# Transformer block on eight cores: the FFN's up product as three fp32r passes, fewer products on zeros at the start, output weights centred earlier, part of the logits earlier

**Trace summary.** The page is one execution under the profiler, slowest core; times in us unless marked ns, Lnnn a source line. Parts: engine busy times, 40 slices in busy tenths (PEclk is TensorE's granted clock), DMA queues, the critical chain, the costliest instruction groups (busy, mean ns, idle before and its releaser), DMA issues.

```text
span 127.8 us, 1875 instructions; the slowest of 8 cores (122.8 to 127.8 us)
## 1 busy us (share of the span) xinstructions
PE 114.8 (90%) x512; PEld 88.7 (69%) x512; DVE 45.3 (35%) x117; ACT 32.4 (25%) x75; POOL 30.8 (24%) x45
## 2 busy tenths in 40 slices
PE   5969897799995599999999999999998999999960
PEld 1448375577773467888778878799986797777740
DVE  0003787498404001001742202466044405642242
ACT  3002730126023021143112425132271006622000
POOL 4009928097930200005150200061000200000011
PEclk9999888758888555788888888888888578888887
DMA  0999998899200000000000000000000000000002
GB/s 10 217 281 328 326 321 221 215 332 397 96 0 3 3 0 5 0 0 0 0 0 0 0 0 5 0 0 3 0 5 0 0 0 0 0 0 5 0 0 82
DMA packets 2128, 9.11 MB, mean 71 GB/s; under 512 B 253, under 2 KB 663, under 8 KB 1431
## 3 DMA queue, kind: packets, MB, share of 16 engines
q1 hardware_dynamic: 1911, 8.42, 21.2%
q10 hardware_dynamic: 208, 0.58, 2.1%
HBM read 8.74 MB, written 0.26 MB: 70 GB/s over the span
## 4 chain that ended last, share of the span: by engine, by line
PE 78%; DMA 5%; DVE 5%; issue 4%; POOL 2%; ACT 2%; POOLq 1%; DVEq 0%; ACTq 0%
PE D L912 15%; PE U L901 12%; DMA x<-d_x 5%; PE M L1107 5%; PE M L901 4%; PE D L1032 4%; PE T L1107 4%; PE M L957 3%; PE M L1010 3%; PE T L821 3%; PE M L834 3%; PE U L1032 2%; PE T L1032 2%; PE M L965 2%; PE D L857 2%
## 5 line engine op out<-in xcount | busy, mean ns | idle before, releaser
L398 POOL TENSOR_TENSOR rstd<-mv,mhalf 128x2 f32<-128x2 f32 (+1 forms) x9 | 6.4, 707 | 63.9 <-DVE mv L647 63.9
L912 PE MATMUL D<-dn_w,r 128*128 128x256 f32 x64 | 21.1, 468 | 0.2 <-ACT r L524 0.2
L912 PEld LDWEIGHTS D<-dn_w,r 128*128 128x128 f32 x64 | 14.5, 235 | 3.5 <-issue 1.1
L901 PE MATMUL U<-x1T,up_w 128*128 128x256 f32 x44 | 15.8, 501 | 0.7 <-DVE x1T L597 0.7
L901 PEld LDWEIGHTS U<-x1T,up_w 128*128 128x128 f32 x44 | 10.4, 246 | 3.3 <-issue 0.9
L524 ACT ACTIVATE r<-U,cols 128x256 f32<-128x256 f32 x11 | 5.2, 475 | 17.5 <-PE U L901 17.5
L828 PE MATMUL U<-zeros 128*128 128x512 bf16 x26 | 7.8, 457 | 1.5 <-DVE zeros L591 1.5
L1107 PE MATMUL M<-mdn,hb 128*128 128x256 f32 x20 | 7.3, 460 | 0.0
L1107 PE MATMUL T<-mdn,hb 128*128 128x256 f32 x20 | 6.8, 437 | 0.0
L623 DVE SCALAR_TENSOR_TENSOR stage<-stage 128x512 f32<-128x512 int32 x8 | 6.7, 853 | 0.0
L410 POOL TENSOR_TENSOR stack<-late,stack 48x512 fp32r<-48x512 f32 (+2 forms) x5 | 6.3, 1264 | 0.3
(11 more groups left out here) (184 smaller groups left out, 182.4 us busy)
## 6 DMA issues: line engine op xcount, KB each, us to landing
stage<-d_q SPq DMA_DIRECT2D x3, 1024.0 KB, 14.5
mup<-d_moe_up SPq DMA_DIRECT2D x1, 1280.0 KB, 24.6
mdn<-d_moe_dn SPq DMA_DIRECT2D x1, 1280.0 KB, 27.3
stage<-d_q SPq DMA_DIRECT2D x2, 512.0 KB, 9.5
l<-d_l SPq DMA_DIRECT2D x1, 520.0 KB, 20.9
x<-d_x SPq DMA_DIRECT2D x2, 256.0 KB, 7.2
late<-d_lora ACTq DMA_DIRECT2D x1, 480.0 KB, 6.8
rows<-d_rows SPq DMA_DIRECT2D x1, 256.0 KB, 19.6
```

What stands on the lines that cost most here:

```text
L398: g.tensor_tensor(rstd[n][:, at], mv[n][:, at, 1], mhalf[:, 0:at.stop - at.start], ALU.pow).then_inc(ln_r[n], 1)
L901: op = mm(u_bank(n), up_w[:, t, k * P:(k + 1) * P], x1T[:, t, half(h)], start=t == 0, stop=t == DT - 1, skip_group_check=True)
L912: return mm(presum(2, 2 * h + c), rbuf[n % RING][:, tok(c)], dn_w[:, k, :], start=k == 0 and (c == 0 or h == 1), stop=k == HT - 1, skip_gr ...
```

**Starting point.**

- time, median of 3 runs: 129.66 us (128.93 to 130.43)
- the profiled execution's own time: 129.31 us
- span of its slowest core (8 cores: 122.8 to 127.8): 127.8 us
- PE busy (matmul): 114.8 us, 90%
- DVE / ACT / POOL busy: 45.3 / 32.4 / 30.8 us
- chain that ended last, by engine: PE 78%, DMA 5%, DVE 5%, issue 4%
- PE L901 (FFN up), 64 records: 22.0 us busy
- PE L912 (FFN down), 64 records: 21.1 us busy
- PE L828 (products on zeros), 26 records: 7.8 us busy

**Computes.**

```python
energy = einsum('bci,bcj->bij', x, x); out = einsum('bcj,bij->bci', x, softmax(energy))   # layer 1
w_up = dequant4bit(w_up_q, w_up_scale).T                                                  # layer 2, H = 1024
y1 = x1 @ w_up + b_up + x1 @ w_up_lora_a @ w_up_lora_b
x2 = relu(y1)
y2 = x2 @ w_down + b_down + x2 @ w_down_lora_a @ w_down_lora_b
# layer 3: token shift with a gate, layernorm, k and v, a scan over the tokens, output = states @ W_output
# layer 4: top-2 of 8 experts (H = 128) by softmax of x @ gate_w, plus a shared expert (H = 256), GELU
```

**Patch.** The up weights and x1 transposed are each split into a high part (rounded to fp32r) and a low part (the rest), and an up step becomes six fp32r products in place of two fp32 ones: high by high, high by low, low by high, for each of two halves of D. For this each up fold gets two more steps: ScalarE copies the sum from PSUM into the high part (hi.n), VectorE subtracts it from the sum into the low part (lo.n), and the sum itself now stays in PSUM. The copy of x1 transposed out of PSUM becomes two steps too, ScalarE's and then VectorE's, for every tile. add.1 now stands behind x1T.1 on VectorE. The first stretch of products on zeros has 6 in place of 18. wo_mean moves from behind up.6 to behind up.0 on ScalarE, wo_centre ahead of gate_consts on GpSimd. The logits' part that needs x2 alone moves ahead of resid.4; the part that needs the scan's states stays. The buffers of the last layer (hb) now lie in the space of the codes.

```diff
@@ -42,27 +42,27 @@
 
 PLAN = {
     "pe": """
-    warm.18 energy.0 energy.1 energy.2 energy.3 xT.0 xT.1 xT.2 xT.3 warm.6 PT.0 PT.1 warm.2 attn.0 attn.1 lora.0 lora.1 attn.2 attn.3
+    warm.6 energy.0 energy.1 energy.2 energy.3 xT.0 xT.1 xT.2 xT.3 warm.6 PT.0 PT.1 warm.2 attn.0 attn.1 lora.0 lora.1 attn.2 attn.3
     lora.2 lora.3 x1T.0 x1T.1 up.0 up.1 up.2 lora.4 up.3 down.0 down.1 lora.5 up.4 up.5 down.2 down.3 x1T.2 lora.6 up.6 wo_turn up.7
     down.4 lora.7 down.5 x1T.3 compose.0 down.6 compose.1 down.7
     up.8 up.9 centre y2T.0 y2T.1 down.8 up.10 shift.1 shift.0 down.9 up.11 down.10 up.12 y3T.1 y3T.0 down.11 x2T.1 kv.0 up.13 down.12 rbc.0
     up.14 down.13 up.15 down_last.0 down_last.1
-    h.0.0 y2T.2 y2T.3 h.0.1 shift.3 shift.2 h.0.2 y3T.3 y3T.2 h.0.3 kv.1 x2T.3 h.0.4 rbc.1 h.1.0 resid.4.0 resid.4.1 h.1.1
-    outp.0 outp.1 logits hS.0.2.1.3 h.1.2 h.1.3 h.1.4 rbc4 hS.4.6.5.7 hS.8.9 gT resid.5.0 resid.5.1 gbc.0 gbias edown.0 edown.1 gbc.1 edown.2 edown.3
+    h.0.0 y2T.2 y2T.3 h.0.1 shift.3 shift.2 h.0.2 y3T.3 y3T.2 h.0.3 kv.1 x2T.3 h.0.4 rbc.1 h.1.0 logits resid.4.0 resid.4.1 h.1.1
+    outp.0 outp.1 logitsS hS.0.2.1.3 h.1.2 h.1.3 h.1.4 rbc4 hS.4.6.5.7 hS.8.9 gT resid.5.0 resid.5.1 gbc.0 gbias edown.0 edown.1 gbc.1 edown.2 edown.3
     gbc.2 edown.4 edown.5 gbc.3 edown.6 edown.7 edown_last.0 edown_last.1
     """,
     "act": """
-    softmax.0 softmax.1 soft_scale.0 soft_scale.1 xT.2 xT.3 PT.0 lora_hi x1T.0 up.0 up.1 up.2 gate_consts
-    up.3 up.4 up.5 x1T.2 up.6 wo_mean up.7 wo_turn x1T.3 compose.0 compose.1 b2_high up.8 up.9 y2T.0 up.10 up.11 keep_scale.0
+    softmax.0 softmax.1 soft_scale.0 soft_scale.1 xT.2 xT.3 PT.0 lora_hi hi.0 x1T.0 x1T.1 hi.1 up.0 wo_mean up.1 up.2 gate_consts
+    hi.3 up.3 up.4 hi.5 up.5 x1T.2 up.6 up.7 wo_turn x1T.3 compose.0 compose.1 b2_high up.8 up.9 y2T.0 up.10 up.11 keep_scale.0
     y3T.1 y3T.0 up.12 x2T.1 up.13 kv_copy.0 up.14 kv_tanh.0 kv_exp.0 up.15
     y2T.2 y2T.3 keep_scale.2 y3T.3 y3T.2 kv_copy.1 x2T.3 kv_tanh.1 kv_exp.1 gelu_table
     states_up gating rbc4 x3.0 x3.1 gelu.0 gelu.1 gT gelu.2 gelu.3 gelu.4 gelu.5 gelu.6 gelu.7 gelu.8 gelu.9
     """,
     "dve": """
     softmax.0 softmax.1 xT.0 soft_recip.0 soft_recip.1 soft_scale.0 soft_scale.1 xT.1 PT.1 deq.0 deq.1
-    ln_sum.1.0 ln_sum.1.1 ln_aggr.1.0 ln_aggr.1.1 add.0 ln_apply.1.0 ln_apply.1.1 add.1 x1T.1
-    ln_sum.1.2 ln_sum.1.3 ln_aggr.1.2 ln_aggr.1.3 deq.2 add.2 ln_apply.1.2 ln_apply.1.3 deq.3 add.3 deq.4 add.4
-    deq.5 add.5 deq.6 add.6 deq.7 add.7 y2.0 y2.1 centre ln_sum.2.0 ln_sum.2.1 ln_aggr.2.0 ln_aggr.2.1 y2T.1
+    ln_sum.1.0 ln_sum.1.1 ln_aggr.1.0 ln_aggr.1.1 add.0 ln_apply.1.0 ln_apply.1.1 lo.0 x1T.0 x1T.1 add.1 lo.1
+    ln_sum.1.2 ln_sum.1.3 ln_aggr.1.2 ln_aggr.1.3 deq.2 add.2 ln_apply.1.2 ln_apply.1.3 deq.3 add.3 lo.3 deq.4 add.4
+    deq.5 add.5 lo.5 deq.6 add.6 x1T.2 deq.7 add.7 x1T.3 y2.0 y2.1 centre ln_sum.2.0 ln_sum.2.1 ln_aggr.2.0 ln_aggr.2.1 y2T.1
     kv_consts keep.0 keep.1 keep_scale.1 y3.1 y3.0 ln_sum.3.1 ln_sum.3.0 ln_aggr.3.1 ln_aggr.3.0 kvn.0 wkv.0 scan.0
     y2.2 y2.3 ln_sum.2.2 ln_sum.2.3 ln_aggr.2.2 ln_aggr.2.3 keep.3 keep.2 keep_scale.3 y3.3 y3.2
     ln_sum.3.3 ln_sum.3.2 ln_aggr.3.3 ln_aggr.3.2 kvn.1 wkv.1 scan.1
@@ -70,7 +70,7 @@
     egate.2 egate.3 ln_sum.5.0 ln_aggr.5.0 ln_sum.5.1 ln_aggr.5.1 ln_apply.5.0 ln_apply.5.1
     """,
     "pool": """
-    consts stack_up stack_more ln_rstd.1.0 stack_dn ln_rstd.1.1 stack_last with_bias.0 with_bias.1 gate_consts with_bias.2 with_bias.3 l1_fold wo_centre
+    consts stack_up stack_more ln_rstd.1.0 stack_dn ln_rstd.1.1 stack_last with_bias.0 with_bias.1 wo_centre gate_consts with_bias.2 with_bias.3 l1_fold
     b2_split ln_rstd.2.0 x2n.1 ln_rstd.3.0 ln_rstd.2.1 x2n.3 ln_rstd.3.1 ln_rstd.4.0 ln_rstd.5.0 ln_rstd.5.1
     """,
 }
@@ -154,8 +154,9 @@
 
 
         stage = sb("stage", [P, 8 * 2 * FOLD])
+        hb = [stage[:, p * FOLD:(p + 1) * FOLD].rearrange("p (u c) -> p u c", u=2) for p in range(NU // 2)]
         mup, mdn = sb("mup", [P, NU, DT, P]), sb("mdn", [P, NU, D])
-        up_w = sb("up_w", [P, DT, H])
+        up_hl = pair("up_w", [P, DT, H])
         dn_w = sb("dn_w", [P, HT, D])
 
         late = sb("late", [P, N_LORA])
@@ -167,10 +168,9 @@
 
         x1 = sb("x1", [P, NS, D])
         x1res = sb("x1res", [P, NS, D])
-        x1T = sb("x1T", [P, DT, T])
+        x1T_hl = pair("x1T", [P, DT, T])
         x2n, x2T = sb("x2n", [P, 2, D]), sb("x2T", [P, DT, HALF])
         rbuf = [sb(f"r{i}", [P, HALF]) for i in range(RING)]
-        hb = [sb(f"hb{p}", [P, 2, HALF]) for p in range(NU // 2)]
 
         rows = sb("rows", [P, 2, D])
         gate_bc, bdown_bc = rows[:, 0, :], rows[:, 1, :]
@@ -228,7 +228,7 @@
         x2_own = sem("x2_own")
         rbc_ps, kv_sb, kvn_done, centred, means_ps = (
             sem(n) for n in ("rbc_ps", "kv_sb", "kvn_done", "centred", "means_ps"))
-        deq_done, lora_ps, added = sem("deq_done"), sem("lora_ps"), sem("added")
+        deq_done, lora_ps, added, fold_hi, fold_lo = (sem(n) for n in ("deq_done", "lora_ps", "added", "fold_hi", "fold_lo"))
         lora_made, lora_hi, up_stacked, dn_stacked = (sem(n) for n in ("lora_made", "lora_hi", "up_stacked", "dn_stacked"))
         wo_summed, wo_done, wo_ps, wo_t, comp_ps, comp_sb = (
             sem(n) for n in ("wo_summed", "wo_done", "wo_ps", "wo_t", "comp_ps", "comp_sb"))
@@ -267,7 +267,7 @@
         def turned_to(name, s):
             if name == "PT":
                 return PT[:, s, :], turn_bank(name, s)
-            whole = {"xT": xT, "y2T": y2T, "y3T": y3T, "x1T": x1T, "x2T": x2T}[name]
+            whole = {"xT": xT, "y2T": y2T, "y3T": y3T, "x1T": x1T_hl[0], "x2T": x2T}[name]
             return whole[:, :, tok(s // 2 if name == "x2T" else s)], turn_bank(name, s).rearrange("p (t c) -> p t c", t=DT)
 
 
@@ -281,7 +281,11 @@
 
         def fold_into(n):
             kind, c = FOLDS[n]
-            return up_w[:, :, c * D:(c + 1) * D] if kind == "up" else dn_w[:, 2 * c:2 * c + 2, :]
+            return up_hl[0][:, :, c * D:(c + 1) * D] if kind == "up" else dn_w[:, 2 * c:2 * c + 2, :]
+
+
+        def up_folds(n):
+            return sum(kind == "up" for kind, _ in FOLDS[:n + 1])
 
 
         def wc_at(u):
@@ -512,6 +516,11 @@
                 for side, at in ((1, slice(L_DNB, N_LORA)), (0, slice(L_DNA, L_DNB))):
                     a.activation(stack[:, at], lora[:, at], ACT.Copy, scale=cols[0:K3, C_LA + side:C_LA + side + 1]).then_inc(lora_hi, 1)
 
+            def fold_high(n):
+
+                act.wait_ge(added, n + 1)
+                a.activation(fold_into(n), fold_area(n), ACT.Copy).then_inc(fold_hi, 1)
+
             def up(n):
                 h, k = divmod(n, HT)
                 r = n % RING
@@ -580,7 +589,7 @@
 
             run("act", {**{n: (lambda s, n=n: turn_copy(n, s)) for n in TURNS},
                         "lora_hi": lora_high, "wo_mean": wo_mean_step, "wo_turn": wo_copy, "compose": compose, "states_up": states_up,
-                        "rbc4": rbc4, "x3": x3_step, "softmax": softmax, "soft_scale": soft_scale, "up": up, "gate_consts": gate_consts,
+                        "rbc4": rbc4, "x3": x3_step, "softmax": softmax, "soft_scale": soft_scale, "hi": fold_high, "up": up, "gate_consts": gate_consts,
                         "b2_high": b2_high, "keep_scale": keep_scale, "kv_copy": kv_copy,
                         "kv_tanh": kv_tanh, "kv_exp": kv_exp, "gelu_table": gelu_table, "gating": gates_tanh,
                         "gT": gates_turned, "gelu": gelu})
@@ -591,10 +600,15 @@
             v.memset(zeros[:], 0.0).then_inc(made_zero, 1)
 
             def turn_copy(name, s):
-
-                dve.wait_ge(turn_ps, nth("pe", (name, s), names=TURNS))
                 dst, src = turned_to(name, s)
-                v.tensor_copy(dst, src).then_inc(turn_dve, 1)
+                if name == "x1T":
+
+                    dve.wait_ge(turn_act, nth("act", (name, s), names=TURNS))
+                    v.tensor_tensor(x1T_hl[1][:, :, tok(s)], src, f32(dst), ALU.subtract).then_inc(turn_dve, 1)
+                else:
+
+                    dve.wait_ge(turn_ps, nth("pe", (name, s), names=TURNS))
+                    v.tensor_copy(dst, src).then_inc(turn_dve, 1)
 
             def softmax(i):
 
@@ -627,7 +641,14 @@
 
                 dve.wait_ge(deq_done, nth("dve", ("deq", n)))
                 dve.wait_ge(lora_ps, n + 1)
-                v.tensor_tensor(fold_into(n), fold_area(n), folded(n), ALU.add).then_inc(added, 1)
+                dst = fold_area(n) if FOLDS[n][0] == "up" else fold_into(n)
+                v.tensor_tensor(dst, fold_area(n), folded(n), ALU.add).then_inc(added, 1)
+
+            def fold_low(n):
+
+                dve.wait_ge(fold_hi, up_folds(n))
+                c = FOLDS[n][1]
+                v.tensor_tensor(up_hl[1][:, :, c * D:(c + 1) * D], fold_area(n), f32(fold_into(n)), ALU.subtract).then_inc(fold_lo, 1)
 
             def ln_sum(n, s):
                 if n in (2, 3):
@@ -785,7 +806,7 @@
```

(22 more changed lines are left out.)

**Outcome.** Run time went down by 13.3%.

The changed kernel took 112.59 us (median of 4 executions, 111.97 to 113.66), the kernel before 129.62 us in the same comparison: a ratio of 0.867, with a 95% interval of 0.853 to 0.880. The gain is 17 us where 6.3 was forecast; the range went down to 118.5 us only.

What follows compares the result with a forecast made beforehand. From 56 us TensorE is almost never idle; before that the chain runs through DMA, softmax and folding. Terms sum to -6.0, from 129.7 to 123.7 us; with clock gains cut, 123.3 us was predicted, range 118.5 to 127.5.

Steps and rivals of the forecast that it cites:

- The wait for the centred output weights: At the output weights, TensorE's 2.76 us wait goes since they come ten microseconds earlier: minus 2.7 us.
- the low clock behind it: Behind that wait, nine microseconds at 0.50 cost 3.4 us against 0.81; 3.0 us of them counted as saved.
- minus 1.3 for the logits: The logits' x2 part fills TensorE's half-microsecond wait for the scan; with the shorter low-clock stretch behind it, minus 1.3 us.
- Slower energy products: At the start, six zeros end near 4 us, x lands at 8 us, energy likely starts slow: plus 2.0 us.
- FFN up as six fp32r passes: FFN up steps go from 1.05 to about 0.80 us; 16 save some 4.0 us, 1 us taken back for latencies.
- the split parts: x1T's high and low parts in turn, plus 0.5 us; add, copy, subtract and third fold on full VectorE, plus 1.5.
- The rival named in the prediction: Energy at low clock and VectorE waits in folds hold 0.50 until 50 us: 131.5 us; slower by over 1% 0.07.

**Why the time fell by 17 us and not by 6.**

**The main cause: the granted clock of the later stages rose from 0.81 to 1.00 on the slowest core, and the six zero products did that.** The prediction read 0.81 in all stages from 56 us on as a given of the chip and sized every gain by it. It was a consequence of the start. With 18 products on zeros ahead of x, the energy products ran at full speed (16 records in 3.69 us), and near 12.5 us pairs of neighbouring cores fell from 1.00 to 0.81 and stayed there: 38 of 84 pairs over 21 executions of the kernel before, at least one in 20 of them. A core at 0.81 had a span of 127.3 us, the others 112.2 us (medians), and the time is the slowest core's. With 6 zero products energy runs at a granted 0.50 at first (6.67 us), and no pair of the changed kernel fell (0 of 16). With 6 alone put in the kernel before, 2 of 24 pairs fell and it took 119.70 us in place of 129.3; with 18 put back in the changed kernel, 12 of 24 fell and it took 121.45 us in place of 112.59.

**What in the start does it is shown in part.** Energy products on real data at full speed have a share in it. In the kernel with 18 zero products and with the early centring and logits part, 1 of 20 pairs fell when the same energy instructions read a tile of zeros, and 12 of 24 when they read x. The two were run on different chips, but beside the first the kernel before had 9 of 28. Full speed on real data is not the only way, though: with 6 zero products ahead of x, slow energy and eighteen zero products behind energy, 4 of 20 pairs fell, where the three kernels with slow energy and six zero products behind it had 3 of 56 together, not run beside it. With fast energy and no zero products behind it 4 of 16 fell. Whether the length of the unbroken run counts beside the data stays open.

The Trainium skill, in "TensorE: Matmul & The Clock Gate", section "Seeing it yourself", tells of a peak-current limiter that takes the clock to 13/16 once three cores of a die run dense matmuls, and that all-zero operands do not trip it. The level (0.81) and the part on zero data agree with the runs. Two things differ, and the measurement decides: here pairs of cores fell and not always whole dies (in one execution cores 2 and 3 at 0.83 beside 0 and 1 at 0.98 to 1.00, in another 0 and 1 at 0.80 to 0.82 beside 2 and 3 at 0.93 to 0.95), and the eight cores of the changed kernel were busy with real products for 61 to 62 of the 64 us from 40 to 104 us, at 1.00 from 46 us on at the latest, and kept it.

**The sum, one part after the other.** The kernel before took 129.3 us beside these runs. With 6 zero products in place of 18 it took 119.70 us (minus 9.6), with the early centring and logits part as well 110.36 us (minus 9.3), and with the fp32r passes as well, which is the changed kernel, 112.59 us (plus 2.2). The prediction had plus 2.0, minus 7.0 and minus 1.0 for these three. So the step that failed is the one on the zero products: it counted what they cost the energy products and put what they do to the clock of the later stages at nothing. That is 11.6 us, more than the whole miss; the moves gave 2.3 us more than forecast and the passes 3.2 us less.

**The sum in executions in which no pair was at 0.81.** It rests in part on single executions. The kernel before took 117.14 us (there was one such execution), with the early centring and logits part 107.58 us (one), with 6 zero products on top 110.36 us (median of 4, of which three had no low pair and took 109.8 to 110.4), and with the fp32r passes on top, which is the changed kernel, 112.59 us. So 12.5 of the 17 us are the clock; the other 4.5 are minus 9.6, plus 2.8, plus 2.2.

- *The wait for the centred output weights and the low clock behind it, minus 2.7 and minus 3.0, with minus 1.3 for the logits.* Right in mechanism, a little small: 7.0 us were forecast, and the moves alone gave 9.6 us between single executions, 7.5 us between the median cores that were not at 0.81 (112.2 to 104.7 us) and 8.8 us between those that were (127.3 to 118.5 us). What each of the two moves gave was not measured apart. The wait of 2.76 us is gone with them, and so is the stretch of some ten microseconds at 0.50 behind it.
- *Slower energy products, plus 2.0.* Right: 5.1 to 6.7 us in place of 3.69, and 1.8 us (with the passes) or 2.3 us (without) between median cores not at 0.81. What was missed is that the six zero products which make energy slow also keep the clock up later: a cost of 2 us bought 12.
- *FFN up as six fp32r passes, minus 4.0 plus 1.0 of it given back, with plus 2.0 for the split parts: a net minus 1.0.* Wrong in sign. With fp32 products in their place the changed kernel takes 110.36 us, so the passes cost 2.2 us. The step was sized at 1.05 against 0.80 us, and at 0.81 it is just that. At 1.00 it is 0.86 against 0.71, so the whole saving is 16 x 0.15 = 2.4 us, and in the second half 0.8 us of it arrived. With 18 zero products, where cores at 0.81 set the time, the passes cost only 0.6 us (121.45 against 120.88 us). In the first half the two more steps of each up fold and of x1T make TensorE wait, and this was counted too low: 2.0 us for the split parts. By up.8, the first step of the FFN's second half, the changed kernel is 3.0 us behind (52.78 against 49.74 us), savings included. On a core of it that was at 0.50 for only 3.4 us in this part, TensorE waited three times for the low part of a fold, 3.6 us in all, and took 37.7 us from the end of energy to up.8; a core of the kernel without the passes, also 3.4 us at 0.50, took 34.9 us. Other cores of the changed kernel were at 0.50 for 10 us there and took 37.3 to 38.3 us, so the longer low clock adds little to the waits.

The Trainium skill, "FP8 and Floating Point Precision", section "TensorE Precision Notes", says that a true fp32 product goes through the array four times. The rows agree: 0.86 us for an up step of two fp32 products of 256 columns is eight times 0.107 us, and 0.71 us for six fp32r ones is six times 0.118 us. So six for eight saves a sixth of the step at 1.00, and at 0.81, with 0.80 against 1.05 us, a quarter.

**The rival named in the prediction** was that slow energy and waits in the folds hold the clock at 0.50 until 50 us. Both halves happened, 0.50 for most of energy and again from 28 to 38 us on the slowest core, but the second ended 12 us earlier than that (on two other cores, in two pieces, by 45 us), and neither could outweigh the later stages at 1.00. Its own sum, 11 us lost against 9 won, would give 131.7 and not 131.5 us, and the gains in the forecast add up to 10.0; neither changes anything.

**What to carry to other kernels.**

Read the granted clock of every core, not of the slowest alone: where some cores of one execution stand at 0.81 and others at 1.00 with the same program, 0.81 is not a given, and the stretch in which it sets in (here near 12.5 us) names what to change. Products on zeros to speed up a start are a setting to be measured at the whole kernel's time, as here a start that is 2 us faster cost 12 us behind it. And a gain in passes is to be priced at the clock that the kernel will then have, with the waits that its preparation adds: the passes here save 0.25 us a step at 0.81 and 0.15 us at 1.00, and put the kernel 3 us behind by the middle of the FFN. Where a longer stretch at a low clock stands beside new waits, a core on which the stretch is short tells which of the two sets the time.

**What the runs showed of the hardware.**

- The fall to 0.81 came to pairs of neighbouring cores together, also to a core whose own TensorE was at 0.50 at that time (core 5 beside core 4, near 11.8 us, in the changed kernel with 12 zero products). It came between 11.5 and 13.5 us in every profiled core that fell, and lasted to the end of the kernel, but for stretches at 0.50, behind which the clock came back to 0.81.
- It depends on the data: 12 of 24 pairs with x in the energy products, 1 of 20 with zeros, same instructions and speeds (on two chips; the kernel before had 9 of 28 on the second).
- It is a matter of chance at one and the same program: with 18 zero products and the early centring and logits part 12 of 24 pairs, and one execution in six with none. The share seems to differ between chips too: the kernel before had 19, 10 and 9 of 28 pairs on three of them.
- The granted clock in the rows can hide a slow start: on five cores of the changed kernel it reads 1.00 from 8 to 12 us, while their energy products took 5.1 to 6.6 us and not 3.69. There the duration tells the clock.
- An fp32r product of 256 columns followed the one before it after 0.12 us at 1.00, 0.13 us at 0.81 (0.80 us for six) and 0.21 us at 0.50.
- A first fp32r product behind fp32 ones is followed after about 0.3 us and the later ones by 0.12 us each (timeline of the changed kernel):

```profile
56.87 0.47 PE L923 MATMUL U<-x1T_hi,up_w_hi 128*128 128x256 f32 x1
57.17 0.28 PE L923 MATMUL U<-x1T_lo,up_w_hi 128*128 128x256 f32 x1
57.29 0.28 PE L923 MATMUL U<-x1T_hi,up_w_lo 128*128 128x256 f32 x1
```

This is no time lost: in the chain, up and down steps in turn still take 0.71 and 0.86 us.
